# Two layers of one group share stages with layers of the other; biases move to VectorE; guests drop warming products

### What is the reference?

```python
x = x + 0.5 * L0_ffn(ln(x)); x = x + L0_attn(ln(x)); x = x + 0.5 * L0_ffn(ln(x))   # mixture of experts, attention
x = x + 0.5 * L1_ffn(ln(x)); x = x + L1_attn(ln(x)); x = x + 0.5 * L1_ffn(ln(x))   # gated experts, state space
x = x + 0.5 * L2_ffn(ln(x)); x = x + L2_attn(ln(x)); x = x + 0.5 * L2_ffn(ln(x))   # binarised MLP, delta rule
x = x + 0.5 * L3_ffn(ln(x)); x = x + L3_attn(ln(x)); x = x + 0.5 * L3_ffn(ln(x))   # attention + 8 experts
# L2_ffn: gelu(x @ bw1.T + b1) @ bw2.T + b2                 width 128 -> 512 -> 128
# L2_attn begins: q, k, v = silu(causal_conv(x @ W)); fir_short (5 taps), fir_long (64 taps) of v; l2norm(q), l2norm(k)
# L3_attn: xm = x + scale * mamba(rms(x)); xm = xm + scale * mlp(rms(xm), m)
#          xa = mix(xm, x0); xa = xa + scale * attention(rms(xa)); xa = xa + scale * mlp(rms(xa), a)
# mlp(n): relu(n @ fc) ** 2 @ proj                          width 128 -> 512 -> 128 (the square-rectifier layer)
# L3_ffn: x1 = x + attention(x, biases bq bk bv bo); x1 + sum over experts of gate * mlp_e(x1)
```

### Which lines change?

In the loop, the short layer of the first group (`L2Ffn`) shares a stage with the `m` square-rectifier layer of the second, and the projection stage (`L2Project`) with the `a` one; both square-rectifier layers are guests. The state of the second group (`L3State`) moves to the top of the arena so that it lives beside the other group's tiles. The loop's stages change order. In the second half the two square-rectifier layers run alone. The biases of `L2Ffn` and of `L3Ffn` (`bv`, `bo`) were products with a row of ones; now VectorE adds them. `Norm` issues warming products only where its view has `warm`: every guest view and the `L2Ffn` with four banks have it off.

```diff
     def tensor(self, pe, bank):
-        for _ in range(self.WARM):
+        for _ in range(self.WARM if k.warm else 0):
             nc.tensor.matmul(bank[:, 0:2 * P], k.identb[:, 0:P], k.identb[:, 0:2 * P], start=True, stop=True)
...
 class L2Ffn:
-                       extra=(kit.row("ones", 0, P, hi=1), kit.w("L2f_b2")), use=self.use)
+                       use=self.use)
...
     def vector(self, dve):
         self.norm.vector(dve)
         yield
+        k = self.k
+        dve.wait_ge(k.sem("norm_n"), T)
+        k.own["dve"].step(k.nc.vector.scalar_tensor_tensor(k.x[:, :, :], k.w("L2f_b2").unsqueeze(1).to_broadcast([P, T, D]),
+                                                           0.5, k.x[:, :, :], ALU.mult, ALU.add))
...
 class L3Ffn:
-            nc.tensor.matmul(o, k.nT[:, t * P:(t + 1) * P], k.w("L3f_Wv"), start=True, stop=False)
-            ins = nc.tensor.matmul(o, ones, k.w("L3f_bv"), start=False, stop=True)
+            ins = nc.tensor.matmul(o, k.nT[:, t * P:(t + 1) * P], k.w("L3f_Wv"), start=True, stop=True)
...
-            nc.tensor.matmul(o, self.aT[:, t * P:(t + 1) * P], k.w("L3f_Wo"), start=True, stop=False)
-            ins = nc.tensor.matmul(o, ones, k.w("L3f_bo"), start=False, stop=True)
+            ins = nc.tensor.matmul(o, self.aT[:, t * P:(t + 1) * P], k.w("L3f_Wo"), start=True, stop=True)
...
-        nc.vector.tensor_copy(self.v, b[2][:, :].rearrange("p (t d) -> p t d", t=T)).then_inc(k.sem("v_kept"), 1)
+        every = lambda name: k.w(name).unsqueeze(1).to_broadcast([P, T, D])
+        nc.vector.tensor_tensor(self.v, b[2][:, :].rearrange("p (t d) -> p t d", t=T), every("L3f_bv"), ALU.add)\
+            .then_inc(k.sem("v_kept"), 1)
+        dve.wait_ge(k.sem("norm_turned"), 1)
+        own.step(nc.vector.tensor_tensor(k.n[:, :, :], k.n[:, :, :], every("L3f_bo"), ALU.add))
...
 class L2Project:      (tensor; scalar, vector and gpsimd get yields at the same places)
-        self.norm.tensor(pe, b[7])
+        self.norm.tensor(pe, b[3])
+        yield
         pe.wait_ge(k.sem("nT"), 1)
...
         ins.then_inc(k.sem("beta_made"), 1)
+        yield
         pe.wait_ge(k.sem("v_act"), 1)
+        if self.beside:
+            pe.wait_ge(self.beside.sem("y_used"), 1)
...
         dve.wait_ge(k.sem("pre"), 1)
         self.taps(dve, (self.c[2], self.pre[2], 0, "L2a_conv_v", 0, 4, "conv2"))
         silu(0, self.vf[:, :, FIR - 1:], 2)
+        yield
         dve.wait_ge(k.sem("pre"), 2)
...
 class L3Mlp:
     def tensor(self, pe):
         self.norm.tensor(pe, self.k.bank[7])
+        yield
         pe.wait_ge(self.k.sem("nT"), 1)
-        self.mlp.tensor(pe)
+        yield from self.mlp.tensor_units(pe)
...
-        second = View(kit, kit.x_second, False)
+        second = View(kit, kit.x_second, False, warm=True)
...
-        middle = [L3Mamba(second, s3), L3Mlp(second, s3, "m", False), L3Attention(second, s3),
-                  L3Mlp(second, s3, "a", True)]
-
-        first_half = [l1_ffn, Alone(l1_attn), l1_ffn, Alone(l2_ffn), project, delta, Alone(mix), Alone(l2_ffn)]
-        second_half = [Alone(l3_ffn)] + middle + [Alone(l3_ffn)]
-        both = [l1_ffn, Beside(l1_attn, l3_ffn, (1, 2, 1, 2)), l1_ffn, Alone(l2_ffn)] + middle + \
-            [project, delta, Beside(Chain(mix, l2_last), l3_ffn, (1, 1, 1, 1, 1, 1, 2, 2, 2, 2, 2, 3, 2, 2, 2, 2))]
+        l2_four = L2Ffn(View(kit, kit.x, False, (0, 1, 0, 0, 2, 2, 3, 3)), binarised)
+        mamba, attention = L3Mamba(second, s3), L3Attention(second, s3)
+        beside_project = View(kit, kit.x_second, True, at=PROJECT_END)
+        project_beside = L2Project(kit, s2, beside_project)
+        m_mlp, a_mlp = L3Mlp(beside_project, s3, "m", False), L3Mlp(beside_project, s3, "a", True)
+
+        first_half = [l1_ffn, Alone(l1_attn), l1_ffn, Alone(l2_ffn), Alone(project), delta, Alone(mix), Alone(l2_ffn)]
+        second_half = [Alone(l3_ffn), mamba, Alone(m_mlp), attention, Alone(a_mlp), Alone(l3_ffn)]
+        both = [l1_ffn, Beside(l1_attn, l3_ffn, (1, 2, 1, 2)), l1_ffn, mamba, Beside(l2_four, m_mlp, ()), attention,
+                Beside(project_beside, a_mlp, (1, 5)), delta,
+                Beside(Chain(mix, l2_four), l3_ffn, (1, 1, 1, 1, 1, 1, 2, 2, 2, 2, 2, 3, 2, 2, 2, 2))]
```

More of the change, by code:

```diff
@@ L39 @@
 BESIDE_AT = 15488
+PROJECT_END = 17120
 PAGE = 8192
@@ L63 @@
 class Kit:
+    warm = True
     def __init__(self, nc, ctx, columns, width):
@@ L131, with __init__ @@
 class View:
-    def __init__(self, kit, x, beside, banks=None):
-        self.kit, self.nc, self.ctx, self.x, self.beside = kit, kit.nc, kit.ctx, x, beside
+    def __init__(self, kit, x, beside, banks=None, warm=False, at=BESIDE_AT):
+        self.kit, self.nc, self.ctx, self.x, self.beside, self.warm = kit, kit.nc, kit.ctx, x, beside, warm
         self.identb, self.maskb, self.selb = kit.identb, kit.maskb, kit.selb
         if beside:
-            self.n, self.nT, self.arena = kit.n_beside, kit.nT_beside, kit.arena[:, BESIDE_AT:]
+            self.n, self.nT, self.arena = kit.n_beside, kit.nT_beside, kit.arena[:, at:]
             self.bank = [kit.bank[i] for i in (4, 5, 6, 7, 6, 7, 6, 7)]
@@ L889, in tensor @@
         k, nc, b = self.k, self.k.nc, self.k.bank
-        ones = k.row("ones", 0, P, hi=1)
         self.norm.tensor(pe, b[7])
@@ L1019, in l3ffn_weights @@
         "L3f_bq": f["bq"].reshape(P, 1), "L3f_bk": f["bk"].reshape(P, 1),
-        "L3f_bv": f["bv"].reshape(1, D), "L3f_bo": f["bo"].reshape(1, D),
+        "L3f_bv": spread(f["bv"]), "L3f_bo": spread(f["bo"]),
         "L3f_router": f["Wg"], "L3f_bg": spread(f["bg"]),
@@ L2329, with __init__ @@
 class L2Project:
-    def __init__(self, kit, st):
-        self.k, self.st = kit, st
+    def __init__(self, kit, st, beside=None):
+        self.k, self.st, self.beside = kit, st, beside
         mem = st.mem
@@ L2346, in __init__ @@
         self.part = [mem(GT) for _ in range(4)]
+        assert mem.at <= PROJECT_END, mem.at
     @staticmethod
@@ L2404, in scalar @@
         k, nc, b = self.k, self.k.nc, self.k.bank
-        self.norm.scalar(act, b[7])
+        self.norm.scalar(act, b[3])
+        yield
         for n, i in enumerate((2, 0, 1)):
@@ L3007 @@
 class L3State:
+    AT = ARENA - 3 * T * D
     def __init__(self, kit, prep):
-        self.prep, self.mem = prep, Arena(kit)
-        self.x0, self.xm, self.t = self.mem(T, D), self.mem(T, D), self.mem(T, D)
-        self.after = self.mem.at
+        self.prep, top = prep, Arena(kit)
+        top.at = self.AT
+        self.x0, self.xm, self.t = top(T, D), top(T, D), top(T, D)
+        self.mem, self.after = Arena(kit), 0
 def rows_of(kit, name, shape):
@@ L3061, in __init__ @@
         self.S = [kit.arena[:, conv_at + i * 3 * P:conv_at + (i + 1) * 3 * P] for i in range(8)]
+        assert mem.at <= st.AT, mem.at
         self.steps = [(pair, s) for pair in range(4) for s in range(NB)]
@@ L3245, in __init__ @@
         self.k, self.st, self.which, self.last = kit, st, which, last
-        mem = st.mem
-        mem.at = st.after
+        mem = Arena(kit)
         self.norm = Norm(kit, mem, st.xm, RMS_EPS, rms=True)
@@ L3251, in __init__ @@
                        down=lambda u: kit.row(f"L3a_{which}_proj", u * P, (u + 1) * P), use=self.use)
+        assert PROJECT_END + mem.at <= st.AT, mem.at
     def use(self, e, y):
@@ L3258, in tensor @@
         self.norm.tensor(pe, self.k.bank[7])
+        yield
         pe.wait_ge(self.k.sem("nT"), 1)
-        self.mlp.tensor(pe)
+        yield from self.mlp.tensor_units(pe)
     def scalar(self, act):
         self.norm.scalar(act, self.k.bank[7])
-        self.mlp.scalar(act)
+        yield
+        yield from self.mlp.scalar_units(act)
     def vector(self, dve):
         self.norm.vector(dve)
-        self.mlp.vector(dve)
+        yield
+        yield from self.mlp.vector_units(dve)
         if self.last:
@@ L3353, in build @@
         project, delta, mix = L2Project(kit, s2), L2Delta(kit, s2), L2Mix(kit, s2)
-        l2_last = L2Ffn(View(kit, kit.x, False, (0, 1, 0, 0, 2, 2, 3, 3)), binarised)
-        middle = [L3Mamba(second, s3), L3Mlp(second, s3, "m", False), L3Attention(second, s3),
-                  L3Mlp(second, s3, "a", True)]
-        first_half = [l1_ffn, Alone(l1_attn), l1_ffn, Alone(l2_ffn), project, delta, Alone(mix), Alone(l2_ffn)]
-        second_half = [Alone(l3_ffn)] + middle + [Alone(l3_ffn)]
-        both = [l1_ffn, Beside(l1_attn, l3_ffn, (1, 2, 1, 2)), l1_ffn, Alone(l2_ffn)] + middle + \
-            [project, delta, Beside(Chain(mix, l2_last), l3_ffn, (1, 1, 1, 1, 1, 1, 2, 2, 2, 2, 2, 3, 2, 2, 2, 2))]
+        l2_four = L2Ffn(View(kit, kit.x, False, (0, 1, 0, 0, 2, 2, 3, 3)), binarised)
[8 more added lines that the diff above has]
+                Beside(Chain(mix, l2_four), l3_ffn, (1, 1, 1, 1, 1, 1, 2, 2, 2, 2, 2, 3, 2, 2, 2, 2))]
         block = ctx.enter_context(nc.Block())
@@ L3478, in pack @@
         "L2f_b1": i["L2_ffn_b1"].reshape(4, P).T,
-        "L2f_b2": i["L2_ffn_b2"].reshape(1, D),
```

(1 more changed line is left out.)

### What did one profiled run look like?

The page is one execution under the profiler, slowest core; times in us unless marked ns, Lnnn a source line. Parts: engine busy times, 40 slices in busy tenths (PEclk is TensorE's granted clock), DMA queues, the critical chain, the costliest instruction groups (busy, mean ns, idle before and its releaser), DMA issues.

```text
span 3706.9 us, 53295 instructions
## 1 busy us (share of the span) xinstructions
PE 2826.4 (76%) x21057; PEld 1970.1 (53%) x21128; DVE 1753.1 (47%) x4614; ACT 1186.5 (32%) x2077; POOL 470.4 (13%) x484
## 2 busy tenths in 40 slices
PE   5483776466688689778898887688989767889768
PEld 3472544365346456545665654465656445666446
DVE  3535454532655356454534645453266455331541
ACT  2024544122432125224132521422344233233143
POOL 0171110044211003000100200010012001000010
PEclk9696888778898599989799899887989989798889
DMA  2250000143010010000001010000101000000000
GB/s 94 98 139 8 6 11 17 31 158 96 18 35 2 1 37 14 22 1 1 2 1 41 1 35 1 1 2 0 33 9 35 1 1 2 1 5 2 1 1 3
DMA packets 48601, 89.39 MB, mean 24 GB/s; under 512 B 4160, under 2 KB 36928, under 8 KB 47808
## 3 DMA queue, kind: packets, MB, share of 16 engines
q1 hardware_dynamic: 37104, 77.27, 6.1%
q0 software_dynamic: 11264, 8.92, 1.6%
HBM read 75.42 MB, written 12.32 MB: 24 GB/s over the span
## 4 chain that ended last, share of the span: by engine, by line
PE 60%; DVE 17%; ACT 7%; DMA 6%; issue 4%; POOL 3%; SPq 1%; POOLq 1%; DVEq 1%; ACTq 0%; another core or an unknown queue 0%
PE bank L534 11%; PE bank L521 10%; PE bank L464 3%; DMA between<-x_out 3%; PE bank L523 3%; DMA between<-arena,route_index 2%; POOL between L2108 2%; PE bank L2368 1%; ACT arena L1579 1%; PE bank L3125 1%; PE bank L467 1%; PE bank L1129 1%; PE bank L1490 1%; PE bank L3089 1%; PE bank L2637 1%
## 5 line engine op out<-in xcount | busy, mean ns | idle before, releaser
L464 PE MATMUL bank<-ident_bf 128*128 128x256 bf16 x1440 | 235.7, 339 | 192.3 <-SPq L120 177.9
L534 PEld LDWEIGHTS bank<-weights_page,arena 128*128 128x128 f32 x2176 | 290.6, 196 | 153.6 <-issue 117.8
L455 POOL TENSOR_TENSOR arena<-arena,weights_sb 128x4 f32<-128x4 f32 x64 | 64.6, 1010 | 2115.7 <-DVE arena L441 1559.3
L534 PE MATMUL bank<-weights_page,arena 128*128 128x128 f32 x2176 | 294.1, 280 | 17.8 <-ACT arena L559 13.9
L464 PEld LDWEIGHTS bank<-ident_bf 128*128 128x128 bf16 x1440 | 170.3, 121 | 249.7 <-issue 201.5
L521 PE MATMUL bank<-nT_beside,weights_page 128*128 128x512 f32 x512 | 279.5, 632 | 5.4 <-DVE arena L658 4.3
L559 ACT ACTIVATE arena<-bank,weights_sb 128x512 f32<-128x512 f32 x288 | 195.8, 686 | 242.8 <-PE bank L521 242.3
L473 ACT COPY nT<-bank 128x512 f32<-128x512 f32 x52 | 30.5, 586 | 515.9 <-PE bank L467 515.9
L580 DVE SCALAR_TENSOR_TENSOR arena<-bank,weights_sb,arena 128x512 f32<-128x512 f32 x128 | 96.0, 750 | 170.3 <-ACT arena L564 170.3
L534 PEld LDWEIGHTS bank<-arena 128*128 128x128 f32 x1024 | 132.6, 191 | 68.4 <-issue 49.8
L705 DVE SCALAR_TENSOR_TENSOR x_second<-bank,arena,x_second 128x128 f32<-128x128 f32 x256 | 72.0, 344 | 199.5 <-PE bank L534 196.7
(11 more groups left out here) (549 smaller groups left out, 5958.7 us busy)
## 6 DMA issues: line engine op xcount, KB each, us to landing
arena<-L_experts SPq DMA_DIRECT2D x32, 768.0 KB, 4.4
arena<-weights_L1f SPq DMA_DIRECT2D x32, 768.0 KB, 4.5
x_next<-between SPq DMA_DIRECT2D x18, 256.0 KB, 2.9
weights_sb<-weights_resident SPq DMA_DIRECT2D x7, 619.5 KB, 7.7
weights_page<-weights_L3f SPq DMA_DIRECT2D x4, 1024.0 KB, 9.0
between<-x_out SPq DMA_DIRECT2D x12, 256.0 KB, 2.4
n_and_scores<-arena SPq DMA_DIRECT2D x8, 288.0 KB, 2.4
weights_page<-weights_first SPq DMA_DIRECT2D x3, 727.5 KB, 8.8
```

Of the source, the lines that this page charges most:

```text
L464: nc.tensor.matmul(bank[:, 0:2 * P], k.identb[:, 0:P], k.identb[:, 0:2 * P], start=True, stop=True)
L534: ins = nc.tensor.matmul(out, self.h[u % 2][:, t * P:(t + 1) * P], self.down(u), start=(i == 0 and t == 0), stop=last and not self.extra, ...
```

### What were the times without the change?

| | |
|---|---|
| median of 3 runs | 3714.58 us (3711.99 to 3717.5) |
| profiled execution | 3708.71 us, its span 3706.9 us |
| PE busy | 2826.4 us (76%) |
| DVE busy | 1753.1 us (47%) |
| ACT busy | 1186.5 us (32%) |
| POOL busy | 470.4 us (13%) |
| mean granted TensorE clock | 0.852 of full speed |
| warming products (L464) | 1440 matmuls, 235.7 us busy |
| chain that ended last | PE 60%, DVE 17%, ACT 7%, DMA 6%, issue 4% |

### What did the forecast say?

No engine was taken as full in the group loop's passes, with TensorE bounding the first merged stage's units. Terms 3 x (4 + 3 + 3) + 10 - 4 = 36 us, taken as 30: 3685 us, range 3650 to 3718.

### Faster or slower?

Change in run time: -2.3%.

The kernel after takes 3637.88 us (median of four runs, 3632.21 to 3646.8), the kernel before, on the same chip, 3716.04 us: ratio 0.9772, 95% interval 0.9747 to 0.9796.

The account below looks back on a forecast made before the run.

Parts of the forecast that it names:

- the bias term: Bias products, 12 per pair of layers in eight places, 0.22 us each: 21 us of TensorE, 10 us saved.
- The share on the critical path: Of the 21 us of TensorE bias products, half was taken as critical, giving 10 us.
- The merges: In the group loop's passes, the first merge was to save 4 us and the second 3 us a pass.
- the 34.1 us: Length before of the two stages that the first merge joins: 17.7 us feed-forward layer and 16.4 us square-rectifier layer.
- the 3 us set aside for the colder clock: First merge: guests no longer warm TensorE, so some microseconds at 1.2 GHz cost about 3, leaving 4 of 7 saved.
- the merged stage at full clock: First merge: normalisations turned about 10 us in, 14 us of TensorE units, 2 to 3 of VectorE: 27 us.
- the guest's units to run ahead of the filter: Second merge: guest's four units follow the value's activation and the filter waits for them, still serial; 3 us saved.
- The clock term: First merged stage: unwarmed TensorE idles most of the first 10 us; time at 1.2 GHz costs about 3 us.
- The warming: Dropping guests' warming products saves perhaps 3 us a pass; second-half layers running alone lose theirs, 4 us back.
- a loss of 4 us in the second half: The layers that run alone in the second half lose their warming: 4 us back.
- The 2.62 us of warming products: The 24 warming products between host's and guest's turn cost 2.62 us on the chain, part of 3 us a pass.
- The strongest way to the other side: Both merged stages stay at 1.2 GHz, the first's 14 us TensorE work doubles; ends near 3740 us; slower 0.10.

### Why was the prediction wrong?

**The main cause.** The time fell by 2.3% mostly because the one-row bias products left TensorE. These are products of a row of ones with a bias row, 96 of them in 24 sets of four, issued in turn with full products of 128 rows. The kernel before with only the biases on VectorE took 3645.0 us against 3721.16 us, 76 us faster; the whole change gave 78 us (3716.04 to 3637.88). The merging that gives the change its name, alone and with all warming kept, gave 30 us (3690.8 against 3721.16). Dropping the guests' warming, alone, cost 10 to 12 us (3733.53 us against 3721.16; ratio 1.0027, interval 1.0007 to 1.0047). The merging's gain and the warming's loss nearly cancel in the whole change. With the biases moved and the stages merged but all warming kept, the kernel took 3610.41 us against 3721.43: 111 us, about the 76 and the 30 together.

**The step that failed: the size of the bias term.** The prediction priced a bias product at 0.22 us, the pace of full products in a row, and took half of the 21 us of TensorE work as critical: 10 us. The number of products was right; both the price and the share were not. In the kernel before, one-row and 128-row products alternate, and there each product, the full one too, takes 0.415 us, so a set of four bias products costs 8 x 0.415 - 0.89 = 2.4 us, 58 us in 24 sets. Two runs show what the price hangs on. With the same products issued four in a row a set (the four bias products and the four full ones they add to) fell from 3.3 to about 2.2 us and the kernel took 3683.04 us against 3721.16, 38 less. With the order kept and the bias products padded to 128 rows, a product began every 0.22 us and the kernel took 3661.4 us against 3721.43, 60 less, though nothing was removed. So some four fifths of the gain of the moved biases is to be had without VectorE: it is the change between a one-row and a 128-row product, twice per bias product, that was dear. In the alternation a product's weight load began together with the product, 0.415 us after the load before it; with padded rows it began 0.11 us ahead of its product. The Trainium skill, page "TensorEngine Tiling (Array Packing)", section "Key Properties", states that changing the tiling mode drains TensorE. The pace of 0.415 us alternating and 0.22 us with equal rows agrees with it if a one-row product counts as another mode, which these runs don't show. The length of a load does not make it: a one-row load instruction takes 182 ns and a 128-row one 192 ns here. The Trainium skill, page "TensorE: Matmul & The Clock Gate", section "LDWEIGHTS (loading the stationary operand)", says that the load's time goes by columns and not by rows. The trace agrees to 10 ns.

**The share on the critical path.** The prediction took half of the removed work as critical; the 76 us are more than all 58 us of it. The mix stage (the last of a pass: the delta rule's mix and `L2Ffn` beside `L3Ffn`) has three sets, 7.3 us, and lost 8.5, 16.1 and 12.2 us in the three passes when the biases moved (128.3, 135.8 and 131.5 us to 119.7, 119.7 and 119.3). The slow alternation went with a lower clock: the stretch from 15 to 28 us into that stage ran at 1.2 GHz in one pass before and at 2.4 GHz with the biases moved, with TensorE busy all the time in both. That the clock hangs on the alternation is shown by the padded products: with the same number of instructions in the same order the stage took 121 us in all three passes, at a clock of 0.92 against 0.91, 0.85 and 0.88 before, and the mean clock of the whole kernel was 0.858 to 0.866 in its four runs, against 0.848 to 0.853 in the seven of the kernel before beside them. By what rule, the runs don't tell; nor do they tell why it is low in one pass and not in the next. In the three L1 stages (L1 attention beside `L3Ffn`), with some 14 us of bias products, only 3 us came of it: 127.2 us before in the second pass, 125.1 us with the biases moved. Some of the 76 us may be chance: the three delta-rule stages of the loop, whose code is the same, were together 7 us shorter in the profile of the kernel with the moved biases.

**The merges.** Forecast were 4 and 3 us a pass. Measured by the stages, the first gives 3.4 us with all warming and the bias products kept (31.8 to 28.4), and as much as the change has it, where 2.2 of its 5.6 us (31.8 to 26.2) are the moved bias. That the 4 came near is luck: the 34.1 us that the two stages were said to take are 31.8, the 3 us set aside for the colder clock were 0.2 (26.2 us cold, 26.0 warm), and the merged stage at full clock, 27 us by the forecast, took 28.4. Its second normalisation was turned 7.1 to 8.2 us into the stage and not at 10 as the prediction had it, 4 us behind the first. The second merge gives 6.0 to 7.1 us with a warmed guest (55.9 and 57.0 to 49.9 us) and 3.0 to 4.1 us as the change has it (52.9 us). The forecast left the guest's units to run ahead of the filter there, and that held: its last products began at 1734.68 us and the filter's first at 1737.44. The clock term had been put on the first merge and belonged to the second.

**The warming.** The prediction booked dropping it as a gain of 3 us a pass and a loss of 4 us in the second half. It is a loss almost everywhere: the kernel after with all warming products back took 3610.41 us (ratio 0.9719 against 0.9772 for the change), 20 to 27 us less. The 2.62 us of warming products on the chain of an L1 stage were read as a cost, but that stage is longer without them: 128.4 us cold (clock 0.88) and 124.9 us warm (0.92). The projection stage takes 52.9 and 50.0 us, the rectifier layers alone 17.2 and 18.7 against 15.8 and 17.1 us. Only in the mix stage did they cost, 0.7 to 1.0 us.

**The strongest way to the other side** was that both merged stages would stay at 1.2 GHz. They ran at 0.87 and 0.94 of the full clock. The first lost next to nothing by it (with warming its clock is 1.00 and it takes 26.0 us, against 26.2), the second 3 us a pass.

### What carries over to other kernels?

Before a small matmul is priced by the pace of its neighbours, look at its rows and its place in the timeline: a one-row product between 128-row float32 ones cost 0.61 us (2.4 us per four) where a padded one cost 0.22, so pad it, group it, or give it to an engine with slack. A chain row that shows warming products says where they stand and not what their removal gives: take them away in one run before booking them as a gain. And when a change has three parts, try the least conspicuous one alone.

### What did the runs show that was not expected?

- Alternating one-row and 128-row float32 products pace at 0.415 us each at 2.4 GHz, against 0.22 us with equal rows; two changes per bias product cost 0.39 us.
- The delta-rule stage, whose code is the same everywhere, takes one of two lengths, and its clock goes with it: 66.5 us at 0.80 and 72.6 us at 0.72 in the kernel before, 72.9 us at 0.70 and 66.6 us at 0.80 in the kernel after, in changing order. So a stage that was not touched can move by 6 us, and a difference of that size in one stage of one trace is no sign of the change:

```profile
1769.00:1835.50 66.50, 57.41 (x1061) 50.08 (x1062) 32.76 (x100) 9.38 (x30) 10.43 (x16) 0.80 0.01 2
2441.60:2514.20 72.60, 63.22 (x1060) 54.13 (x1060) 32.89 (x100) 9.36 (x29) 10.43 (x16) 0.72 0.01 2
```

- The 528 unread warming products that the change dropped (24 of 128x256 per normalisation, 87 us of TensorE time in all) were worth their place by 20 to 27 us.
